# An attention and mixture-of-experts kernel: the attention part rewritten, and half of the expert weights split inside the expert blocks

### Which function is being tuned?

```python
def attention(p, k_v, W_k, b_k, ln_gamma, ln_beta):
    kv = k_v @ W_k.T + b_k
    out = jnp.einsum('bij,bjd->bid', p, kv)
    sim = jnp.einsum('bid,bjd->bij', out, kv) * scale
    mu = jnp.mean(sim, axis=-1, keepdims=True)
    var = jnp.var(sim, axis=-1, keepdims=True)
    sim = (sim - mu) * jax.lax.rsqrt(var + EPS) * ln_gamma + ln_beta
    return jax.nn.softmax(sim, axis=-1)

def moe(x):
    top_logits, top_indices = jax.lax.top_k(x @ router_w, TOPK)
    scores = jax.nn.softmax(top_logits, axis=-1)
    ...
        f1 = permuted * mask @ w1[e]
        g, u = jnp.split(f1, 2, axis=-1)
        act = jax.nn.silu(g) * u
        out = out + jnp.where(mask, act @ w2[e], 0.0)
    ...
    shared = jax.nn.silu(x @ w_gate) * (x @ w_up) @ w_down
    return combined + shared

x = x + jnp.tanh(g_xattn[0]) * attention(_layernorm(x), ctx_512, ...)
x = x + jnp.tanh(g_ffn[0]) * moe(_layernorm(x))
```

### Which lines change?

- Attention: the keys are centred (their mean over each batch, from one more small matmul, is subtracted), so that the similarity has mean zero by itself. The factor of the layer norm of x goes into the variance term, so its own reciprocal root is gone; ScalarE takes the sum of squares of the second half's similarities. Scaling by the factor and by gamma becomes one VectorE instruction. The second half's softmax, sums and norm move behind the first matmuls of the shared part.
- Shared weights: GpSimd's products and subtractions are gone. ScalarE scales into the high part in halves of the columns, VectorE takes the low part in quarters.
- Experts: the weights of experts 0 to 3 are split in the slots, those of 4 to 7 in the blocks (`late`); one norm matmul for an expert takes the place of two, and a block waits for its own expert's low part alone. Factors are kept by expert and looked up by register.
- The shared part's first three "up" slots use three pairs of banks (before: two), and the blocks are written out in place of the loop.
- Loads: the host lays the inputs out by partition, the small ones are joined into one, and tokens are numbered so that a partition holds eight neighbouring rows.

```diff
+        EARLY = E // 2
+        NORM_SLOTS = (6, 10, 16, 21)
+        def late(i, lag):
+            e, r = divmod(i - lag, 3)
+            return EARLY + e if r == 0 and 0 <= e < E - EARLY else None
...
         def turn(hf, c):
-            return c % (2 + hf)
+            return c % 3 if hf or c < 3 else (c + 1) % 2
...
         @block.gpsimd
-            for m in range(2):
-                pool.wait_ge(scales_ready, m + 1)
-                pool.tensor_tensor(raws[:, m * NS:(m + 1) * NS], raws[:, m * NS:(m + 1) * NS], wide(wscale_s[:, m:m + 1], NS),
-                                   ALU.mult).then_inc(scaleds_ready, 1)
-            for m in range(2):
-                pool.wait_ge(highs_ready, m + 1)
-                pool.tensor_tensor(wsl[:, m, :, :].rearrange("p k f -> p (k f)"), raws[:, m * NS:(m + 1) * NS],
-                                   wsh[:, m, :, :].rearrange("p k f -> p (k f)"), ALU.subtract).then_inc(lows_ready, 1)
...
         @block.vector
+            def shared_low(g):
+                cols = slice(g * GW, (g + 1) * GW)
+                for m in range(2):
+                    dve.wait_ge(highs_ready, g // 2 * 2 + m + 1)
+                    raw = raws[:, m * NS:(m + 1) * NS].rearrange("p (k f) -> p k f", k=KC)
+                    dve.scalar_tensor_tensor(wsl[:, m, :, cols], raw[:, :, cols], wscale_s[:, m:m + 1], wsh[:, m, :, cols],
+                                             ALU.mult, ALU.subtract).then_inc(lows_ready, 1)
...
-            rsqrt(rx[:, :], var[:, :], 0, NT)
-            link(dve.tensor_scalar(rx[:, :], rx[:, :], SCALE, None, ALU.mult))
...
+            def scored(t):
+                dve.scalar_tensor_tensor(z_sb[:, t, :], sim_of(t), rs[:, t:t + 1], gam_sb, ALU.mult, ALU.mult).then_inc(z_ready, 1)
...
+            between = [x_stats(t) for t in range(HT, NT)]
+            rsqrt(rs[:, 0:HT], var[:, 0:HT], 0, HT, between, negative=True)
+            softmax_in(0, HT)
...
             normed(0)
-            for t in range(HT, NT):
-                largest(t)()
+            shared_low(0)
             hT_low(0)
+            shared_low(1)
+            softmax_in(HT, NT)
+            shared_low(2)
             weights(HT, NT)
...
+            for i in range(NB):
+                e = expert_of(i)
+                if i:
+                    if i + 1 < NB:
+                        x_low(i + 1, (i + 1) % 3)
                     a_low(i - 1)
+                if i == 0:
+                    low1_of(EARLY - 1, 1)
+                if i == 1:
+                    low2_of(EARLY - 1)
+                if late(i, 2) is not None:
+                    scale_of(late(i, 2))
+                for k in range(KC):
+                    if late(i, 3 + k) is not None:
+                        low1_of(late(i, 3 + k), k)
+                if late(i, 5) is not None:
+                    low2_of(late(i, 5))
+                mult(i, e)
+                y_factor(i, e)
+                if i:
+                    y_sum(i - 1)
...
         @block.tensor
-            pe.wait_ge(low1_ready, KC * E)
             pe.wait_ge(sact_ready, 2 * SC)
             def up_side(i, s, e, side):
                 if side == 0:
                     pe.wait_ge(xl_ready, i + 1)
+                    pe.wait_ge(low2_ready, e + 1)
...
-            up(0, 0, expert_of(0))
-            pe.wait_ge(low2_ready, E)
...
-            with pe.Fori(1, (NB - 2) // 3) as j:
...
+            for i in range(NB):
+                if i:
+                    if i + 1 < NB:
+                        trans_x(i + 1, (i + 1) % 3, 16 * ((i + 1) // 3 + 1))
                     trans_a(i - 1)
+                if late(i, 2) is not None:
+                    norm(late(i, 2))
+                up(i, i % 3, e_up)
+                e_next = expert_of(i + 1) if i + 1 < NB else None
+                if i == 0:
+                    pe.wait_ge(sum_ready, NT)
+                else:
+                    down(i - 1, e_down)
+                e_down, e_up = e_up, e_next
```

More of the change, by code:

```diff
@@ L3, with gated_attention_moe @@
 from contextlib import ExitStack
-def gated_attention_moe(nc, x, xT, ctxT, wkT, bk, gamma, beta, g_att, g_ffn, rw, w1, w2, wg, wu, wd, out):
+def gated_attention_moe(nc, x, xT, ctx_w, bk, small, w1, w2, wg, wu, wd, out):
     f32 = mybir.dt.float32
@@ L16, in gated_attention_moe @@
     P = 128
-    T, D = x.shape
-    NT = T // P
+    NT, D = x.shape[1:]
+    T = NT * P
     HT = NT // 2
     KC = D // P
-    C = ctxT.shape[0]
+    C = ctx_w.shape[0]
     NBATCH = 4
     TB = T // NBATCH
-    E = rw.shape[1]
+    E = w1.shape[0]
     TOPK = 2
-    F2 = w1.shape[2]
+    F2 = w1.shape[2] // KC
     F = F2 // 2
     FC = F // P
-    SI = wg.shape[1]
+    SI = wg.shape[2]
     SC = SI // P
+    GROUPS = 4
+    GW = SI // GROUPS
     NB = (TOPK * T + E * (P - 1)) // P
@@ L60, in gated_attention_moe @@
         h_sb = xT_sb[:, :, :].rearrange("p k (a d) -> p (k a) d", d=D)
[L62 to L67, removed]
+        early = sb("early", [P, 4 * T + C])
+        ctx_wk = early[0:C + 1, 0:T + C]
+        ctx_sb, wk_sb = ctx_wk[:, 0:T], ctx_wk[:, T:]
+        ctxc_sb, kvT_sb, oT_sb = (early[0:C, i * T + C:(i + 1) * T + C] for i in range(1, 4))
+        saT = early[:, 0:4 * T].rearrange("p (a n) -> p a n", n=512)
+        params = sb("params", [P, 2 * D + KC * E + 2])
+        gambet = params[:, 0:2 * D]
         gam_sb, bet_sb = gambet[:, 0:D], gambet[:, D:2 * D]
-        gates = sb("gates", [P, 2])
+        rw_sb = params[:, 2 * D:2 * D + KC * E].rearrange("p (k e) -> p k e", k=KC)
+        gates = params[:, 2 * D + KC * E:]
         tanhs = sb("tanhs", [P, 2])
-        rw_sb = sb("rw_sb", [P, KC, E])
         wsh = sb("wsh", [P, 2, KC, SI], f16)
@@ L166, in gated_attention_moe @@
         up_f = sb("up_f", [P, 2])
[L167 to L176, removed]
+        sumsq = sb("sumsq", [P, E, 3])
+        wsum = sb("wsum", [P, E, 2])
+        nexp_i = sb("nexp_i", [P, E, 2], i32)
+        nexp = sb("nexp", [P, E, 2])
+        wscale = sb("wscale", [P, E, 2])
+        silu_e = sb("silu_e", [P, E])
+        act_e = sb("act_e", [P, E])
+        y_x = sb("y_x", [P, 1])
+        y_e = sb("y_e", [P, E, 2])
+        y_f = sb("y_f", [P, NB, 2])
         sg = sb("sg", [P, 512])[:, :]
-        sgs = (sg, gambet[:, :], mid[:, HT + 2:, :].rearrange("p t d -> p (t d)"))
+        sgs = (sg, gambet, mid[:, HT + 2:, :].rearrange("p t d -> p (t d)"))
+        sg_first = h_sb[:, HT + 2:, :].rearrange("p t d -> p (t d)")
         flat = mid[:, :, :].rearrange("p t d -> p (t d)")
@@ L218, in gated_attention_moe, with gate_out, used @@
             sem(n) for n in ("aT_done", "ah_ready", "al_ready", "y_done", "yhi_ready", "y_ready", "y_added"))
-        SIM_BANK = (0, 1, 5, 7)
-        G_BANK, U_BANK, Y_BANK = (0, 1, 3), (2, 7, 4), (3, 4, 7)
+        SIM_BANK = (0, 1, 3, 6)
+        G_BANK, U_BANK, Y_BANK = (0, 1, 3), (2, 7, 4), (7, 4, 3)
         def turn(hf, c):
-            return c % (2 + hf)
+            return c % 3 if hf or c < 3 else (c + 1) % 2
+        def gate_out(hf, c):
+            return sg_first if not hf and c == 2 else sgs[turn(hf, c)]
+        def used(hf, c):
+            if c < 3:
+                return None
+            return max(n for n in range(c) if turn(hf, n) == turn(hf, c)) + hf * SC + 1
         def sim_of(t):
@@ L272, in _ @@
[L272 to L277, removed]
@@ L398, in scale1_of @@
[L398 to L402, removed]
[L404 to L408 removed]
+                    if negative and n == 2:
+                        link(dve.scalar_tensor_tensor(q, p, 0.5, v, ALU.mult, ALU.mult), between)
+                        link(dve.scalar_tensor_tensor(to, q, 1.5, y, ALU.subtract, ALU.mult), between)
+                    else:
+                        link(dve.scalar_tensor_tensor(q, p, -0.5, v, ALU.mult, ALU.mult), between)
+                        link(dve.scalar_tensor_tensor(to if n == 2 else y, q, 1.5, y, ALU.add, ALU.mult), between)
@@ L447, in _, with centre @@
-            link(dve.tensor_scalar(rx[:, :], rx[:, :], SCALE, None, ALU.mult))
+            def centre(hf):
+                cols = slice(hf * 2, hf * 2 + 2)
+                link(dve.tensor_reduce(cmean[0:C, cols], ctx_sb[0:C, hf * 512:(hf + 1) * 512].rearrange("c (b j) -> c b j", b=2), AX.X, ALU.add))
+                link(dve.tensor_scalar(cmean[0:C, cols], cmean[0:C, cols], -1.0 / TB, None, ALU.mult))
+                for b in range(hf * 2, hf * 2 + 2):
+                    last = dve.tensor_scalar(ctxc_sb[:, b * TB:(b + 1) * TB], ctx_sb[0:C, b * TB:(b + 1) * TB],
+                                             cmean[0:C, b:b + 1], None, ALU.add)
+                last.then_inc(ctxc_ready, 1)
@@ new lines, in _, with x_stats, x_variance @@
+            dve.wait_ge(ctx_in, 16)
+            centre(0)
+            centre(1)
+            def x_stats(t):
+                return lambda: mark(dve.bn_stats(stats[:, t, :], x_sb[:, t, :]))
+            def x_variance(a, b):
+                for t in range(a, b):
```

(175 more changed lines are left out.)

473 lines of the change are left out of this document (187 added, 286 removed).

### What does the profiler show before the change?

The page is one execution under the profiler, slowest core; times in us unless marked ns, Lnnn a source line. Parts: engine busy times, 40 slices in busy tenths (PEclk is TensorE's granted clock), DMA queues, the critical chain, the costliest instruction groups (busy, mean ns, idle before and its releaser), DMA issues.

```text
span 259.3 us, 4079 instructions
## 1 busy us (share of the span) xinstructions
PE 219.8 (85%) x1215; PEld 136.9 (53%) x1217; DVE 165.5 (64%) x439; ACT 131.6 (51%) x205; POOL 81.3 (31%) x69
## 2 busy tenths in 40 slices
PE   8983053599898999799899899999999999999940
PEld 2552021365543886344687566657566566566620
DVE  3588999978838899999398354444534544445420
ACT  1228370576838958798861343443444435434320
POOL 5005549000000000005120156465555564652422
PEclk9898559599769999999999999999999999999995
DMA  5799600202423460637800323324324333242231
GB/s 148 267 383 403 220 3 0 81 0 82 153 94 106 147 236 15 228 100 252 274 24 1 100 43 48 76 40 61 61 40 62 61 50 72 40 61 40 23 41 20
DMA packets 17550, 26.93 MB, mean 104 GB/s; under 512 B 2018, under 2 KB 13666, under 8 KB 17538
## 3 DMA queue, kind: packets, MB, share of 16 engines
q1 hardware_dynamic: 13122, 20.74, 23.5%
q0 software_dynamic: 4416, 6.03, 14.0%
HBM read 21.39 MB, written 5.37 MB: 103 GB/s over the span
## 4 chain that ended last, share of the span: by engine, by line
PE 62%; DVE 20%; ACT 6%; DMA 6%; issue 4%; POOLq 1%; DVEq 0%; ACTq 0%
PE bank L1062 20%; PE bank L1084 6%; DMA out_rows<-stage,rows 6%; PE bank L1030 4%; PE bank L1016 4%; PE bank L1018 4%; PE bank L1017 4%; PE bank L889 3%; PE bank L1074 3%; PE bank L1087 3%; ACT w1h L759 3%; PE bank L993 2%; DVE w1l L407 2%; PE bank L910 2%; DVE mid L475 2%
## 5 line engine op out<-in xcount | busy, mean ns | idle before, releaser
L1062 PE MATMUL bank<-w1h,mid 128*128 x184 | 59.2, 379 | 0.2
L340 POOL DMA_INDIRECT mid<-h_rows,rows x23 | 25.4, 1106 | 98.5 <-DVE rows L660 73.8
L359 POOL DMA_INDIRECT out_rows<-stage,rows x23 | 36.5, 1589 | 49.5 <-DVE stage L731 45.9
L721 DVE SCALAR_TENSOR_TENSOR xT_sb<-bank,act_f,sg 128x512 f32<-128x512 f32 x23 | 17.3, 751 | 30.6 <-PE bank L1062 30.6
L1062 PE MATMUL bank<-w1l,mid 128*128 x92 | 34.9, 379 | 0.0
L865 ACT ACTIVATE stage<-bank,y_f 128x256 f32<-128x256 f32 x23 | 10.9, 473 | 45.5 <-PE bank L1087 45.5
L1030 PE MATMUL bank<-wd_sb,early 128*128 128x256 f32 x128 | 29.4, 383 | 0.0
L1062 PEld LDWEIGHTS bank<-w1h,mid 128*128 128x128 f16 x184 | 18.0, 98 | 21.0 <-issue 3.3
L731 DVE SCALAR_TENSOR_TENSOR stage<-bank,y_fl,stage 128x256 f32<-128x256 f32 x23 | 11.1, 484 | 27.8 <-DMA out_rows<-stage,rows 16.3
L857 ACT ACTIVATE sg<-bank,silu_f 128x512 f32<-128x512 f32 x23 | 15.8, 687 | 21.2 <-PE bank L1062 21.2
L889 PE MATMUL bank<-warm 128*128 128x512 bf16 x44 | 14.7, 506 | 13.4 <-ACT mid L809 12.1
(11 more groups left out here) (187 smaller groups left out, 377.1 us busy)
## 6 DMA issues: line engine op xcount, KB each, us to landing
stage<-in_w SPq DMA_DIRECT2D x24, 512.0 KB, 4.8
xT_sb<-in_xT SPq DMA_DIRECT2D x2, 512.0 KB, 5.2
x_sb<-in_x SPq DMA_DIRECT2D x2, 512.0 KB, 6.2
w1l<-in_wg SPq DMA_DIRECT2D x1, 1024.0 KB, 10.8
w1l<-in_wu SPq DMA_DIRECT2D x1, 1024.0 KB, 12.8
wd_sb<-in_wd SPq DMA_DIRECT2D x1, 1024.0 KB, 13.1
h_rows<-xT_sb SPq DMA_DIRECT2D x2, 512.0 KB, 2.9
out_rows<-x_sb SPq DMA_DIRECT2D x2, 512.0 KB, 5.3
```

The lines of the kernel that those rows point to most:

```text
L340: pool.indirect_dma_start(out=xg[b % 3], out_offset=None, in_=h_dram, in_offset=bass.IndirectOffsetOnAxis(ap=rows[:, b:b + 1], axis=0)).th ...
L359: pool.indirect_dma_start(out=out, out_offset=bass.IndirectOffsetOnAxis(ap=rows[:, b:b + 1], axis=0), in_=ysb[b % 3], in_offset=None, comp ...
L721: dve.scalar_tensor_tensor(act[:, :], bank[2][:, :], act_f[:, bass.ds(i, 1)], sg, ALU.mult, ALU.mult).then_inc(act_ready, 1)
L1062: last = pe.matmul(bank[(0, 2)[side]][:, :], x_[s][:, k * P:(k + 1) * P], w_[:, bass.ds(e, 1), k, side * F:(side + 1) * F].rearrange("p a ...
```

### How fast was the old version?

| | before |
|---|---|
| median of 3 runs | 261.22 us (258.68 to 262.06) |
| the profiled execution | 261.11 us, span 259.3 us |
| TensorE busy | 219.8 us (85%) |
| VectorE busy | 165.5 us (64%) |
| ScalarE busy | 131.6 us (51%) |
| GpSimd busy | 81.3 us (31%) |
| chain that ended last | PE 62%, DVE 20%, ACT 6%, DMA 6%, issue 4% |
| first matmul of block 0 | 140.2 us after the start |

### What was predicted before the run?

The prediction took VectorE's chain to bound the start, TensorE the rest and the scatter of output rows the tail; it summed its terms to about minus 12 to 16 us and forecast 246 us, range 237 to 254.

### Faster or slower?

Change in run time: -4.7%.

The changed kernel takes 247.97 us (median, 246.41 to 250.32) against 261.64 us for the kernel before, measured beside it: so the medians lie 13.7 us apart. The ratio on record is 0.9533, 95% interval 0.947 to 0.9597; it is taken over the executions in the fast state alone and leaves out one of 250.32 us in a slower state. By it the gain is 12.2 us.

A forecast was written before the change was run, and what follows sets the result against it.

The forecast's parts named there:

- The held steps: Start: four small VectorE steps, 13.5 us in all, read as held up by GpSimd's dropped products; minus 12.5 us.
- The shorter chain and the new subtractions: Start: reciprocal root, four statistics, ScalarE's scaling leave the chain, minus 3; two subtractions ahead of first matmuls, plus 1.5.
- The shared part: Four experts' splits leave it, each about 3.8 us of VectorE and at least as much of ScalarE; perhaps 4 us gained.
- The blocks: Moved splits sometimes delay a block's product: plus 7 us for some 14 blocks; minus 3 for the loop that goes.
- The scatters beside the loads: Scatters already hold the row sums for 16.3 us, and weights' loads now run beside them: plus 2 us.
- The other side: Splits and loads stretch each of 23 blocks by 0.8 us, start gives half: about 263 us; slower given 0.03.

### Why was the prediction right, and where its parts were not?

The forecast was 246 us in a range of 237 to 254; 247.97 us were measured. That the total came so close is in part luck: the start gave 18.6 us where the terms of the forecast add up to 14, the shared part gave nothing where 4 were forecast, and these two errors of about 5 us cancelled. The forecast's own terms add up to minus 12 us, so that its 246 us, 15 below the kernel before, lies 3 lower than its sum.

**The main cause** is that GpSimd's wide products on the shared weights no longer hold up VectorE's chain in the attention part. With these four instructions alone taken off GpSimd (two products and two subtractions), the kernel before went from 261.8 to 251.6 us; with them alone put back, the changed kernel went from 248.0 to 264.1 us, no faster than the kernel before. In the profile of the kernel before, three of VectorE's four long steps end 0.01 to 0.02 us behind one of GpSimd's instructions and the fourth 0.29 us behind one.

**The held steps, forecast at minus 12.5 us.** Right. Without GpSimd's products the stretch from the similarity's variance to the first normed tile shrank by 12.2 us in the kernel before, and with them put back the first normed tile of the changed kernel came 13.5 us later. In whole times the same four instructions were worth about 10 and about 16 us.

**The shorter chain and the new subtractions, forecast at minus 3 and plus 1.5.** Right in sign, too small. The first matmul of the shared part came 18.6 us earlier, so about 6 us came from the rest. With GpSimd's products present in both, it came at 48.6 us in the changed kernel and at 52.8 before, 4.2 earlier. Half of the 6 us was there at the start: the first statistics of the similarities ran at 13.05 us and not at 16.35, with the reciprocal root of x no longer ahead of them. Whether this or the new layout of the loads is why was not tested. The two subtractions ahead of the first matmuls took 1.33 us of VectorE's time (1.5 forecast).

**The shared part, forecast at minus 4.** This is the term that failed. The prediction held that four experts' splits less would give TensorE time back. VectorE's work there did fall, from 71.9 to 60.3 us, but the stretch went from 87.3 to 88.4 us. TensorE's busy time fell from 82.5 to 79.9 us and its idle time rose from 4.8 to 8.5. Its waits for steps of the splits did shrink as forecast, from 4.7 to 1.8 us; but new ones came, 4.1 us for products that free its banks (the memory it sums into) and 2.2 for the routing's table. The second half of the attention now lies in this part, and the rest of the splits is ordered so that ScalarE, working in order, stands at expert 1's high part until VectorE has done the routing's start positions and that expert's scale; only then come the gates that free TensorE's banks. With that scale moved ahead, the 3.0 us wait for a bank was gone and the blocks began 4.1 us earlier, part of it because TensorE's clock stayed higher (0.97 against 0.90 in that stretch), but the wait for the table grew to 3.5 us; the whole took 245.8 us, too close to 248.0 to call a gain. Average busy time said that there was room; the order on one engine was a part of what decided. What share the second half of the attention has, no run took apart.

**The blocks, forecast at plus 7 for the splits and minus 3 for the loop.** Right. The 22 periods from one block's first matmul to the next one's came to 102.9 us before and to 107.8 after. Behind the last split a period took 4.56 us, and 22 of these would be 100.3: so the blocks written out gained 2.5 us and the splits cost 7.5. That the 2.5 us are the loop's is read from the trace alone: before, the longer periods (5.0 and 4.7 us) come back every three blocks, as the loop's passes do. The splits' cost falls in part where forecast: a period that ends with the matmul of a norm, which waits for ScalarE's squares, took 5.9 to 6.1 us, and one in which VectorE does a scale and a low part ahead of the block's product took 5.1. With one of 4.9 that makes eight stretched periods and not 14. With the splits cut to 32 columns the periods came down to 5.1 and 4.56 us, but for one in which a gather came late and the next, with TensorE's clock at 0.60.

**The scatters beside the loads, forecast at plus 2.** Not seen in the time of the changed kernel: the stretch behind the last block's first matmul is 16.3 us against 16.4, and the row sums no longer wait for a scatter. The loads did lengthen transfers there, but it was gathers, two of which took 6.1 and 6.2 us to land beside a 1 MB load and 2.8 without, and they had time to spare. With the late splits cut to 32 columns it showed: one scatter took 6.80 us to land beside a 1 MB load, GpSimd's idle time ahead of scatters grew from 49.2 to 57.0 us, and the kernel took 252.4 us in place of 248, though 2.9 of this came ahead of the blocks.

**The other side,** blocks stretched by 0.8 us each and half the gain of the start lost, did not come: the periods grew by 5.0 / 22 = 0.23 us each, and the start gave back more than forecast.

What stays open: whether the gain of the start that isn't GpSimd's comes from the chain alone or also from the new layout of the loads, which no run took apart; and whether, without the loads beside them, shorter splits would pay in the blocks.

### What carries over to other kernels?

A small instruction that takes microseconds in a trace may be waiting for something that isn't a semaphore: look for another engine's instruction that ends at the same instant, and move that one. An engine that looks free, as GpSimd did, may cost the engine that sets the time more than its own work. When work is moved to where the average share shows room, read the order of steps on the engine that takes it, and what the next limit is: here the gathers and scatters lay right behind the splits.

### What did the runs show of the hardware?

- Not every step of VectorE is held by GpSimd's products: four statistics took 1.40 us together from 37.09 us on in the kernel before, inside GpSimd's 8.38 us, 0.35 us each as elsewhere, and a step of 128 x 4 elements behind them was held for 2.19 us. The timeline of VectorE before:

```profile
37.09 1.40 DVE L491 BATCH_NORM_STATS2 stats<-x_sb 128x6 f32<-128x256 f32 x4
```

- Where GpSimd's instructions followed one another, VectorE got one step done at the end of each, so a chain of small dependent steps paid one GpSimd instruction for each step: 3.32, 3.98 and 3.98 us in a row, in the changed kernel with the products put back.
- VectorE's wide steps go with slower issues on GpSimd too: in the changed kernel seven gathers, each issued just behind the start of a 1.28 us low part, kept GpSimd for 1.88 to 1.92 us; with the late splits cut to 32 columns every gather kept it for 0.94 to 1.00.
- With the late splits cut to 32 columns, a scatter of 128 rows took 6.80 us to land beside a 1 MB load and 3.77 us near the end of the run. In the changed kernel two gathers beside such loads took 6.1 and 6.2 us, and 2.8 without; but three scatters that overlapped the same loads in part took 3.8 to 4.2, so not every one is slowed. The Trainium skill says in "DMA: Bandwidth & Descriptors", section "Issuing engines are not separate DMA queues", that transfers from all engines run on the same 16 DMA engines and interleave; the slower transfers agree with it.
